# Four fused graph layers on eight cores: two of slot 1's adjacency roundings ahead of its high rows, and a later place for V2's second low half and the residual sums

**Profile.** One profiled execution on the slowest core, in us unless ns is written; L12 is line 12 of the kernel. 1 busy time (PEld: TensorE's weight loads), 2 busy tenths in 40 slices (PEclk: granted clock), 3 DMA queues, 4 the chain that ended last, 5 costly groups with the idle time before them and its releaser, 6 DMA issues.

```text
span 503.6 us, 8334 instructions; the slowest of 8 cores (497.0 to 503.6 us)
## 1 busy us (share of the span) xinstructions
PE 454.6 (90%) x2962; PEld 358.0 (71%) x2962; DVE 352.1 (70%) x820; ACT 303.5 (60%) x621; POOL 115.3 (23%) x105
## 2 busy tenths in 40 slices
PE   7758999898999989999998799999899999999990
PEld 6635566465889866889877456566588877889880
DVE  1659778577467665677875988887746773668876
ACT  4238989786366234646754798998745433645642
POOL 1000301001482172110317320000139542001101
PEclk9879999899999999999998999999999999999995
DMA  7889888968800100004179656940420000000002
GB/s 204 270 249 235 230 217 229 265 169 246 261 0 2 62 2 0 1 2 151 39 211 232 142 175 159 225 154 1 138 94 1 1 0 1 1 0 2 0 1 83
DMA packets 31352, 56.12 MB, mean 111 GB/s; under 512 B 2176, under 2 KB 12416, under 8 KB 31232
## 3 DMA queue, kind: packets, MB, share of 16 engines
q1 hardware_dynamic: 31312, 55.60, 40.6%
HBM read 44.06 MB, written 15.73 MB: 119 GB/s over the span
## 4 chain that ended last, share of the span: by engine, by line
PE 67%; DVE 14%; issue 5%; ACT 5%; DMA 5%; POOL 4%; SPq 1%; POOLq 0%; DVEq 0%; ACTq 0%
PE bank L780 12%; PE bank L918 10%; PE bank L757 8%; PE bank L907 7%; PE bank L950 7%; PE bank L736 5%; PE bank L721 3%; PE bank L680 3%; PE bank L739 2%; PE bank L838 2%; PE bank L852 2%; DVE masked L1516 2%; DMA stk<-qk_parts 2%; DMA pT<-in_x_turned 2%; DVE stats L1328 2%
## 5 line engine op out<-in xcount | busy, mean ns | idle before, releaser
L1516 DVE CUSTOM_DVE_ANT_0 masked<-bank,mask 128x512 f32<-128x512 f32 x128 | 85.6, 686 | 35.9 <-PE bank L907 34.4
L1170 ACT ACTIVATE probs<-masked,nmax 128x512 f32<-128x512 f32 x128 | 91.6, 717 | 31.3 <-DVE nmax L1516 31.1
L918 PE MATMUL bank<-ident,probs 128*128 128x128 f32 x512 | 79.2, 278 | 6.7 <-ACT probs L1170 2.7
L918 PEld LDWEIGHTS bank<-ident,probs 128*128 128x128 f32 x512 | 61.0, 142 | 26.7 <-issue 14.7
L907 PE MATMUL bank<-stk 128*128 128x512 f32 x128 | 62.7, 494 | 11.9 <-DMA stk<-qk_parts 5.7
L1405 DVE TENSOR_TENSOR hid_lo<-hid_z_cat,hid_hi 128x512 fp32r<-128x512 f32 x48 | 38.7, 808 | 41.4 <-ACT hid_z_cat L1080 31.1
L1162 ACT ACTIVATE pT<-bank 128x512 f32<-128x512 f32 x80 | 46.7, 584 | 8.7 <-PE bank L918 7.4
L907 PEld LDWEIGHTS bank<-stk 128*128 128x128 f32 x128 | 24.9, 196 | 34.8 <-issue 21.2
L950 PE MATMUL bank<-pT,vn 128*32 128x256 f32 x512 | 40.5, 394 | 2.7 <-DVE ag L1556 2.7
L1072 ACT ACTIVATE hid_hi<-hid_z_cat,vectors 128x512 fp32r<-128x512 f32 x32 | 23.1, 723 | 32.4 <-PE bank L780 31.7
L757 PE MATMUL bank<-stk,v_hi 128*128 128x512 f32 x128 | 41.4, 404 | 0.0
(11 more groups left out here) (167 smaller groups left out, 1058.9 us busy)
## 6 DMA issues: line engine op xcount, KB each, us to landing
stk<-qk_parts SPq DMA_DIRECT2D x64, 256.0 KB, 6.5
qk_parts<-pT SPq DMA_DIRECT2D x8, 512.0 KB, 7.8
qk_parts<-adjT_raw SPq DMA_DIRECT2D x8, 512.0 KB, 5.4
adjT_raw<-in_adj_turned SPq DMA_DIRECT2D x4, 1024.0 KB, 10.9
v_lo<-whole_V SPq DMA_DIRECT2D x4, 1024.0 KB, 12.2
probs<-in_adj SPq DMA_DIRECT2D x2, 1024.0 KB, 12.5
pT<-in_adj SPq DMA_DIRECT2D x2, 1024.0 KB, 13.1
res<-in_x SPq DMA_DIRECT2D x4, 512.0 KB, 9.8
```

What stands on the lines that cost most here:

```text
L918: last = pe.transpose(bank[:, k * P:(k + 1) * P], PR[:, t % PROBS, k * P:(k + 1) * P], ident[:, :])
L1170: act.activation(PR[:, i % PROBS, :], SM[:, i % MASKED, :], ACT.Exp, scale=-1.0, bias=NMAX[:, i % MASKED:i % MASKED + 1], accum_out=RS[:, ...
L1516: dve.tensor_tensor_reduce(SM[:, i % MASKED, :], banks[4 + i % SCORE_BANKS][:, :], MASK[s][:, b, :], -float(HD) ** -0.5, 3.0e38, ALU.add, ...
```

**Starting point.**

| what | value |
|---|---|
| time, median of 3 runs | 505.44 us (504.2 to 505.56) |
| the profiled execution's own time | 505.52 us |
| span of its slowest core (core 3) | 503.6 us; the others 497.0 to 502.0 |
| granted TensorE clock, mean | 0.973 on core 3 |
| busy: PE, DVE, ACT, POOL | 454.6, 352.1, 303.5, 115.3 us |
| chain that ended last, by engine | PE 67%, DVE 14%, issue 5%, ACT 5%, DMA 5%, POOL 4% |

**Task.**

```python
def layer1(x, adj, eps, W1, b1, W2, b2):
    h = (1.0 + eps) * x + einsum('bnm,bmd->bnd', adj, x)
    return relu(h @ W1 + b1) @ W2 + b2                       # 256 -> 512 -> 256

def layer2(x, adj, epsilon, V1, b1, rms_weight, V2, b2):
    agg = epsilon * x + einsum('bnm,bmd->bnd', adj, x)
    h = agg @ V1 + b1                                        # 256 -> 1024
    h = silu(h * rsqrt(mean(h * h, -1) + 1e-6) * rms_weight)
    return h @ V2 + b2                                       # 1024 -> 256

x = layernorm(x + attention(x, adj))      # layer 0
x = layernorm(x + layer1(x, adj, ...))
x = layernorm(x + layer2(x, adj, ...))
x = layernorm(x + layer3(x, adj, ...))    # degrees, softplus
```

**Change tried.** Two edits, both of order alone. ScalarE: in each turn blocks 0 and 1 of slot 1's adjacency are rounded before slot 1's high rows, blocks 2 and 3 after, where all four came after. GpSimd: the wait for slot 1's low rows in layer 1 (`dve_xl` (1, 1)) is gone; in turn 1 V1's low part so follows `rstd(it, 1, 1)` directly; and V2's second low half, with the two residual sums behind it, waits for slot 0's Gram sum (`dve_gram` (0, DC)) instead.

```diff
@@ ScalarE
                     hidden(it, 1, 0, 0)
                     hidden(it, 1, 0, 1)
+                    for m in range(NB // 2):
+                        keep_adjT(it, 1, m)
                     x_hi(it, 0, 1)
-                    for m in range(NB):
+                    for m in range(NB // 2, NB):
                         keep_adjT(it, 1, m)
                     hidden(it, 1, 0, 2)
                     hidden(it, 1, 0, 3)
@@ GpSimd
                     pool.wait_ge(*dve_xl.at(it, (1, 0)))
                     down_lo(it, 2, 0)
                     rstd(it, 1, 1)
-                    pool.wait_ge(*dve_xl.at(it, (1, 1)))
                     if it == 1:
                         v1_lo(it)
+                    pool.wait_ge(*dve_gram.at(it, (0, DC)))
                     down_lo(it, 2, 1)
                     bias(it, 2, 0)
                     bias(it, 2, 1)
```

**Forecast.** The prediction took TensorE to set the pace, the end moving only where it waits: 2.25 + 0.92 + 0.1 = about 3.2 us saved, or 502.2 us. It predicted 502.3 us, range 501.3 to 504.0.

**Outcome.** New time over old: 0.9924, so faster.

The changed kernel took 500.36 us (median of 4 runs, 498.95 to 502.08) against 505.04 us (median of 4, 504.2 to 505.56) for the kernel before. The ratio is 0.9924 with a 95% interval of 0.9896 to 0.9952: 3.8 us faster, give or take 1.4.

A forecast was written before the change was run, and what follows sets the result against it.

The forecast's parts named there:

- The Gram sum gets its 0.69 us back, and TensorE's wait for it goes: Turn 1, VectorE's sum of the Gram halves: 3.82 us falls to 0.69, ending near 181.0, so TensorE's 2.25 us wait goes.
- The waits are worth the idle time in TensorE's matmul row: TensorE's three waits: removing them saves 2.25 us at the Gram sum, 0.92 at the rounding, about 0.1 in turn 2.
- the small wait of turn 2: Turn 2, the Gram sum: it took 1.67 us, but TensorE lost only about 0.1 us to it.
- the forecast's three terms: Savings in TensorE's waits: 2.25 us and 0.92 us in turn 1, 0.1 us in turn 2; sum about 3.2 us.
- The ScalarE part: Turn 1, slot 1: two roundings of 1.2 us fit ScalarE's 1.68 us idle time; TensorE's 0.92 us wait goes.
- Turn 2's gain from it: Turn 2: the 0.91 us wait at 381.48 goes, but is given back at the low hidden block behind GpSimd's queue.
- The moved GpSimd work: After the Gram sum: it falls on VectorE operations reading PSUM, which kept 0.69 us beside GpSimd.

**Why the prediction was right in direction and its range missed by 0.9 us.**

The main cause of the measured outcome: in turn 1 one GpSimd instruction of 4.55 us, the low part of V1, was running when VectorE's sum of the two Gram halves started. The sum waited until it ended (3.82 us in place of 0.69), and TensorE's mean-square product waited for the sum. The times below are of TensorE, from the start of one group of products to the start of the next. From layer 2's first neighbour sums to slot 0's mean square the change took turn 1 from 14.13 to 11.70 us. With V1's low part alone put back in its old place this was 14.12 us again, and the kernel took 504.71 us in one run; cut into four instructions in that same place, it held the sum for 1.80 us, the stretch was 12.10 us, and the kernel took 500.47 us in one run on the same chip. With the GpSimd part of the change alone the ratio to the kernel before was 0.9922 (0.9892 to 0.9953).

Point by point:

- *The Gram sum gets its 0.69 us back, and TensorE's wait for it goes.* Right, on every core and in both turns.
- *The waits are worth the idle time in TensorE's matmul row: 2.25 us for the Gram sum, 0.92 for the rounding, 0.1 in turn 2.* Too small; this is the first step that failed. The idle time runs from a modelled end of the product before. Start to start, the stretch to slot 0's mean square fell by 2.43 us and the one from there to slot 1's mean square by 0.07 (9.76 to 9.69): 2.50. The weight-load row already told more than the matmul row: 2.41 us of idle ahead of it, shown below. The wait for the rounding cost 1.08 + 0.11 = 1.19 us (the latter in the stretch behind it), and the small wait of turn 2 cost 0.33. Each wait cost about 0.25 us more than its matmul row. Together that is 4.0 us; the forecast's three terms add up to 3.27, which it gave as about 3.2.
- *The clock behind the stall.* The forecast had no term for it; this is the second step that failed. Of the cores in kernels that kept this stall of 2.3 us, 18 of 24 went to half clock around its end (4 of 8 in the kernel before, 7 of 8 with the ScalarE part alone, 7 of 8 with V1's low part put back), and each lost about 1.6 us. In the five kernels in which turn 1 has no such stall (the change, the GpSimd part alone, V1's low part in four pieces, V2's half put back, V1's low part of turn 2 moved later) none of the 40 cores did. In the profiled execution before that is 0.8 us on average over the cores.
- *The ScalarE part: two roundings fit into ScalarE's idle time, their data are there, TensorE's wait in turn 1 goes.* Right: with that part alone the stretch from slot 0's to slot 1's layer-1 sums went from 16.89 to 15.81 us.
- *Turn 2's gain from it is given back behind GpSimd's busy queue.* Right: 1.09 us gained, 1.09 lost on the way from slot 1's layer-1 sums to layer 2's first sums (20.50 to 21.59 us). With V1's low part of turn 2 moved behind GpSimd's reciprocal root for slot 0 it was 19.55 us.
- *The moved GpSimd work falls on VectorE operations that read PSUM and costs nothing.* Right: slot 0's and slot 1's low aggregates beside V2's half and the residual sums took 0.69 us each. One thing was not foreseen, and it comes from the ScalarE part: in layer 1 two low hidden blocks now start 0.8 us into two residual sums of 5.2 us and took 4.96 us together, where they had taken 0.9 and 2.6. TensorE did not wait for them.

The weight loads of the same stall, before, core 3:

```profile
184.22 0.30 PEld L813 LDWEIGHTS bank<-vn,ones 128*128 128x128 f32 x2 [2.41 <-issue]
```

Added up by stretches: 1.19 + 2.50 + 0.33 = 4.0 us on every core, and 1.57 us more on each core whose clock had fallen, 4.8 us on average over the eight cores. The mean span fell by 5.0 us, the medians by 4.7, and the ratio says 3.8 us, give or take 1.4. This interval also holds the forecast saving of 3.2 us, so the times alone do not show the terms to be too small; the stretches, which agree over the cores within 0.05 us, do. Of the 0.9 us by which the time lies below the range, some 0.4 us is no matter of the mechanism: the forecast counted from a median before of 505.44 us, and with one more run that median is 505.04. What stays open is how much of the half-clock stretch reaches the metric: the slowest core of the profiled execution before was one that had kept its clock there and was slow in the attention stages.

The mechanism agrees with the Trainium skill, "SBUF — State Buffer", section "Who interferes with whom": a VectorE instruction with two SBUF inputs contends with a GpSimd instruction that reads SBUF, and whoever issues first has the pair of ports for its whole instruction. The runs show it by the end of the sum, 0.55 us behind the end of a 4.55 us and of a 2.39 us instruction alike, and by the four pieces. For the clock, "TensorE: Matmul & The Clock Gate" of the Trainium skill, section "What's actually happening", says that the gate goes by how busy the array has been recently and knows 2.4 and 1.2 GHz. The granted 1.00 and 0.50 agree; behind the same stall three cores in four fell, not all.

**What to carry to other kernels.**

Look for a short VectorE operation with all inputs in SBUF that feeds TensorE, and ask which GpSimd instruction will be running when it starts: it waits for the rest of that one instruction, so move the long one away or cut it into pieces, and look at what it will run beside in its new place. Price a TensorE stall from start to start, or by its weight-load row, and look at the granted clock around its end on all cores: here a 2.3 us stall cost 2.5 us on 6 of 24 cores and about 4.1 us on the other 18. And when a stall is removed, follow the gain to the next thing that did not move: in turn 2 all of the rounding's gain was lost again before layer 2 began.

**What the runs showed of the hardware that was not expected.**

- Behind a stall of 2.3 us the granted clock fell to half on 18 of 24 cores, and behind one of 2.55 us in turn 2, with V1's low part of that turn moved, on 5 of 8. The fall mostly comes after TensorE has resumed (core 0 of the kernel before: products from 180.26, clock 0.54 in the microsecond from 181), on the 18 cores from 0.2 us before to 1.4 us after, and it lasts about 3 us.
- The held engine gets its turn between two GpSimd instructions that are queued back to back, and then GpSimd waits: with V2's half and the residual sums in their old place the residual sums took 5.17 us and not 4.76.
- Four normalisations (`tensor_scalar`), each with one 256-column float32 SBUF input beside its statistics, took 3.43 us beside a GpSimd subtraction and 1.37 us without; the first of them took 2.46 us and ended 0.15 us behind the subtraction. So a second large SBUF input is not needed for this. The Trainium skill, "SBUF — State Buffer", section "Who interferes with whom", lists `tensor_scalar` among the operations that can take the shared pair when their operands meet certain conditions. The 2.46 us agree; whether these operands meet them was not tested.
